# Local attention with the values as standing factor and the turned weights streamed

**Profile.** One profiled execution on the slowest core, in us unless ns is written; L12 is line 12 of the kernel. 1 busy time (PEld: TensorE's weight loads), 2 busy tenths in 40 slices (PEclk: granted clock), 3 DMA queues, 4 the chain that ended last, 5 costly groups with the idle time before them and its releaser, 6 DMA issues. The chain is left out here.

```text
span 4233.9 us, 72373 instructions; the slowest of 8 cores (4207.4 to 4233.9 us)
## 1 busy us (share of the span) xinstructions
PE 3237.8 (76%) x25292; PEld 1904.0 (45%) x25292; DVE 2946.9 (70%) x4608; ACT 2138.5 (51%) x4223; POOL 2271.8 (54%) x2277
## 2 busy tenths in 40 slices
PE   5476778595788754995577989989898989688676
PEld 2122223361222222662335756657576756444565
DVE  5899993456999666544557858767686868366664
ACT  3533343244555411663116867767676767422364
POOL 0398891040899210671137848858485858322543
PEclk8699899797677765997788999999999999877687
DMA  1195470000322000003203323323232323200221
GB/s 46 27 122 108 109 116 27 11 1 8 109 100 100 16 0 15 8 1 110 70 5 118 105 77 106 99 93 105 95 108 91 101 90 102 72 8 1 72 80 45
DMA packets 126827, 283.27 MB, mean 67 GB/s; under 512 B 22119, under 2 KB 39855, under 8 KB 124290
## 3 DMA queue, kind: packets, MB, share of 16 engines
q1 hardware_dynamic: 125506, 275.50, 23.6%
q0 software_dynamic: 960, 3.15, 0.3%
HBM read 216.44 MB, written 62.14 MB: 66 GB/s over the span
## 5 line engine op out<-in xcount | busy, mean ns | idle before, releaser
L2211 POOL TENSOR_TENSOR L_ffn_l_t<-L_ffn_l_t 128x512 f32<-128x512 f32 x364 | 465.6, 1279 | 161.3 <-DVE L_ffn_l_t L2515 161.2
L482 PE MATMUL L_attn_Y<-L_attn_hC,ident 128*128 128x512 f32 x768 | 478.1, 738 | 2.0 <-DVE L_attn_xc L660 2.0
L503 ACT ACTIVATE L_attn_dA<-L_attn_dt,L_attn_A 128x512 f32<-128x512 f32 x384 | 265.6, 692 | 409.4 <-DVE L_attn_h L636 408.5
L2217 POOL TENSOR_TENSOR L_ffn_l_t<-L_ffn_l_t,L_ffn_l_rn 128x512 f32<-128x512 f32 x364 | 379.7, 1043 | 55.2 <-POOL L_ffn_l_rn L2213 2.8
L474 PE MATMUL L_attn_Cb<-L_attn_parts,L_attn_pick 64*128 64x512 f32 x256 | 151.5, 592 | 234.0 <-DVE L_attn_hC L644 191.5
L550 POOL TENSOR_TENSOR L_attn_dBx<-L_attn_dtx,L_attn_BS 128x512 f32<-128x512 f32 x256 | 317.6, 1270 | 11.8 <-DVE L_attn_h L636 7.4
L474 PEld LDWEIGHTS L_attn_Cb<-L_attn_parts,L_attn_pick 64*128 64x128 f32 x256 | 55.1, 215 | 495.1 <-DVE L_attn_hC L644 422.4
L2397 ACT ACTIVATE L_ffn_l_sq<-L_ffn_l_A 128x512 f32<-128x512 f32 x364 | 213.0, 585 | 105.5 <-PE L_ffn_l_A L2265 104.5
L2513 DVE TENSOR_TENSOR L_ffn_l_t<-L_ffn_l_A,L_ffn_tabs_in 128x512 f32<-128x512 f32 x364 | 245.1, 673 | 25.7 <-ACT L_ffn_l_sq L2397 25.3
L2515 DVE TENSOR_TENSOR L_ffn_l_t<-L_ffn_l_A,L_ffn_tabs_in 128x512 f32<-128x512 f32 x364 | 247.9, 681 | 17.3 <-POOL L_ffn_l_t L2211 17.2
L2525 DVE TENSOR_REDUCE L_ffn_l_top<-L_ffn_l_S 128x8 f32<-128x512 f32 (+4 forms) x172 | 111.8, 650 | 201.1 <-PE L_ffn_l_S L2307 200.7
(11 more groups left out here) (422 smaller groups left out, 8696.9 us busy)
## 6 DMA issues: line engine op xcount, KB each, us to landing
L_ffn_vb<-L_ffn_v_rows SPq DMA_DIRECT2D x552, 128.0 KB, 2.9
L_attn_BS<-L_attn_BC_rows SPq DMA_DIRECT2D x128, 512.0 KB, 4.0
L_ffn_v_rows<-L_ffn_l_vt SPq DMA_DIRECT2D x84, 512.0 KB, 2.7
L_attn_CS<-L_attn_BC_rows SPq DMA_DIRECT2D x64, 256.0 KB, 5.2
L_ffn_vb<-L_ffn_v_rows SPq DMA_DIRECT2D x48, 192.0 KB, 2.9
L_ffn_l_wqkv<-in_L_ffn_wqkv SPq DMA_DIRECT2D x5, 1536.0 KB, 8.6
L_ffn_v_rows<-L_ffn_l_vt SPq DMA_DIRECT2D x20, 256.0 KB, 2.2
L_ffn_tabs_in<-in_L_ffn_tabs SPq DMA_DIRECT2D x8, 512.0 KB, 5.4
```

Source lines behind the costliest of these rows:

```text
L482: nc.tensor.matmul(Y[o][:, half(s)], chip.ident[:, :], hC[:, k % HC, :], start=state(s) == 0, stop=state(s) == NS - 1).then_inc(Y_ps, 1)
L503: nc.scalar.activation(dA[k % DA][:, :], dt[:, o, span(s)], ACT.Exp, scale=A[:, o, state(s):state(s) + 1]).then_inc(dA_in, 1)
L2211: nc.gpsimd.tensor_tensor(here, here, t2[:, g % 2, :, :, :], ALU.add).then_inc(sum_in, 1)
L2217: nc.gpsimd.tensor_tensor(flat, flat, rn[:, g % GRING, :].unsqueeze(2).broadcast_to([P, GH, HD]), ALU.mult).then_inc(final_in, 1)
```

**Starting point.**

- time, median of 3 runs (lowest to highest): 4268.94 us (4231.96 to 4323.04)
- profiled execution, its time and its span: 4235.75 us, 4233.9 us
- granted TensorE clock, mean by core: 0.864 to 0.872
- TensorE matmul busy: 3237.8 us, 76%
- VectorE busy: 2946.9 us, 70%
- ScalarE busy: 2138.5 us, 51%
- GpSimd busy: 2271.8 us, 54%

**Reference program.**

```python
def local_attention(q, k, v):
    ...
    bk, bv = (look_around(bk), look_around(bv))   # the block before and the block itself
    sim = jnp.einsum('bhwid,bhwjd->bhwij', bq, bk)
    mask = (i < j) | (i > j + WINDOW) | (j == -1)
    sim = jnp.where(mask, -jnp.finfo(sim.dtype).max, sim)
    attn = jax.nn.softmax(sim, axis=-1)
    out = jnp.einsum('bhwij,bhwjd->bhwid', attn, bv)
    return out.reshape(b, h, n, d)
...
o = local_attention(q, k, v)
x = x + o.transpose(0, 2, 1, 3).reshape(b, n, INNER) @ wo
```

**Modification.** The mix swaps its factors: the values of a sub-block stand (64 or 96 keys by 64 dimensions) and the transposed weights are streamed (32 queries at a time), so that dimensions come out on partitions. The first head of a pair writes partitions 0 to 63 and the second 64 to 127. The copy of the output to SBUF (`ob`) and the transposes back are gone, and the second eviction reads bank `O` in tick 4. Scores and transposes of the weights move ahead of the value projection on TensorE, and on ScalarE the values' eviction moves behind that of the weights.

```diff
-    TURN, MIX, KEEP_OUT, TURN_OUT = 2, 3, 4, 5
+    TURN, MIX, OUT_AT = 2, 3, 4
...
-                need(pe, ob_in, n)
-                for i in range(2 * count // GRP):
-                    for g, (s, f) in enumerate(quads):
-                        slot = (n // UPB * NJ + block_of(s)) % VRING * 4 + s % 4
-                        if stack:
-                            v = vb[:, slot, :, (f + i) * HD:(f + i + 1) * HD]
-                            out = O[g * SUB:(g + 1) * SUB, i * P:(i + 1) * P].rearrange("q (r d) -> q r d", r=2)
-                        else:
-                            v = vb[0:KN, slot, 0, (2 * f + i) * HD:(2 * f + i + 1) * HD]
-                            out = O[g * SUB:(g + 1) * SUB, i * HD:(i + 1) * HD]
-                        mm = nc.tensor.matmul(out, pT[0:KR, n % 2, i, g * SUB:(g + 1) * SUB], v, start=True, stop=True)
+                need(pe, o_in, n)
+                for i in range(count):
+                    for r in range(2):
+                        for g, (s, f) in enumerate(quads):
+                            slot = (n // UPB * NJ + block_of(s)) % VRING * 4 + s % 4
+                            if stack:
+                                keys = slice(r * KN, (r + 1) * KN)
+                                v, weights = vb[keys, slot, r, (f + i) * HD:(f + i + 1) * HD], pT[keys, n % 2, i, g * SUB:(g + 1) * SUB]
+                            else:
+                                head = 2 * (f + i) + r
+                                v, weights = vb[0:KN, slot, 0, head * HD:(head + 1) * HD], pT[0:KN, n % 2, 2 * i + r, g * SUB:(g + 1) * SUB]
+                            mm = nc.tensor.matmul(O[r * HD:(r + 1) * HD, i * P + g * SUB:i * P + (g + 1) * SUB], v, weights, start=True, stop=True)
                 mm.then_inc(av_ps, 1)
-
-
-            def turn_out(n):
-                _, count, rows = unit(n)
-                pe.wait_ge(ob_in, n + 1)
-                wait_for_PT(("o", n))
-                for i in range(count):
-                    mm = nc.tensor.transpose(PT[:, i * P:i * P + rows], ob[0:rows, n % 2, i * P:(i + 1) * P], chip.ident[0:rows, 0:rows])
-                mm.then_inc(ot_ps, 1)
...
-                if at - TURN_OUT in unit_at:
-                    turn_out(unit_at[at - TURN_OUT])
-                if at in values_at:
-                    values(values_at[at])
                 if at in unit_at:
                     scores(unit_at[at])
                 if at - TURN in unit_at:
                     turn(unit_at[at - TURN])
+                if at in values_at:
+                    values(values_at[at])
...
-            def keep_out(n):
-                _, count, rows = unit(n)
-                act.wait_ge(av_ps, n + 1)
-                need(act, ot_ps, n - 1)
-                nc.scalar.activation(ob[0:rows, n % 2, 0:count * P], O[0:rows, 0:count * P], ACT.Copy).then_inc(ob_in, 1)
-
             def outputs(n):
...
-                act.wait_ge(ot_ps, n + 1)
+                act.wait_ge(av_ps, n + 1)
```

More of the change, by code:

```diff
@@ L2110, in local_attention @@
     outs += [(BATCH - 1, n_q - late if n_q - late >= SUB else 0, n_q, NU)]
-    out_at = {tick_of[outs[j][3] - 1] + TURN_OUT: j for j in range(len(outs))}
+    out_at = {tick_of[outs[j][3] - 1] + OUT_AT: j for j in range(len(outs))}
     norm_at = {}
     for b in range(BATCH - 1):
-        done = tick_of[(b + 1) * UPB - 1] + TURN_OUT
+        done = tick_of[(b + 1) * UPB - 1] + OUT_AT
         for later, part in ((2, "lay out"), (2, "mean"), (3, "centre"), (4, "square"), (4, "variance"), (5, "root")):
@@ L2118, in local_attention @@
     FILL_AT = 1
-    TICKS = max([tick_of[-1] + TURN_OUT + 2] + [at + 1 for at, _ in norm_at])
-    through_W, through_PT = [], []
+    TICKS = max([tick_of[-1] + OUT_AT + 2] + [at + 1 for at, _ in norm_at])
+    through_W = []
     for at in range(TICKS):
@@ L2129, in local_attention @@
             through_W.append(("o", out_at[at]))
-        if at - TURN_OUT in unit_at:
-            through_PT.append(("o", unit_at[at - TURN_OUT]))
-        if at - TURN in unit_at:
-            through_PT.append(("p", unit_at[at - TURN]))
     before = {item: through_W[k - 1] if k else None for k, item in enumerate(through_W)}
-    before_PT = {item: through_PT[k - 1] if k else None for k, item in enumerate(through_PT)}
     w_high, w_low, wo, vb = t["w_high"], t["w_low"], t["wo"], t["vb"]
@@ L2145, in local_attention @@
         pT = sbuf(ctx, nc, f"{tag}_pT", [P, 2, 4, P])
-        ob = sbuf(ctx, nc, f"{tag}_ob", [P, 2, UH * HD])
         oT = chip.x[:, 0:PAIRS * n_q].rearrange("p (i q) -> p i q", i=PAIRS)
@@ L2151, in local_attention @@
         (hb_in, late_in, v_ps, v_in, proj_ps, t1_in, t2_in, sq_in, ssq_in, ln_in, rn_in, cap_in, sum_in, final_in, t_ps, turned,
-         s_ps, max_in, sub_in, exp_in, tot_in, rec_in, pt_ps, pt_in, av_ps, weighed, ob_in, ot_ps, o_in, wo_ps, x_in, h_high_in, h_low_in,
+         s_ps, max_in, sub_in, exp_in, tot_in, rec_in, pt_ps, pt_in, av_ps, weighed, o_in, wo_ps, x_in, h_high_in, h_low_in,
          laid_a, laid_d, mean_ps, centred, squared, var_ps, logged, root_in, scaled, normed, v_stored, *v_loaded) = sems
@@ L2183, in turned_back @@
             first = quads[0][0] * SUB - first_q
-            view = PT[:, 0:count * P].rearrange("p (i q) -> p i q", i=count)[:, :, 0:F * rows].rearrange("p i (f q) -> p f i q", f=F)
+            view = O[:, 0:count * P].rearrange("p (i q) -> p i q", i=count)[:, :, 0:F * rows].rearrange("p i (f q) -> p f i q", f=F)
             return F, slice(max(first, 0), first + rows), view[:, :, :, max(-first, 0):rows]
@@ L2253, in wait_for_W @@
                     pe.wait_ge(logged, i + 1)
[L2255 to L2260, removed]
             def product(out, b, tokens, columns):
@@ L2314, in turn @@
                 pe.wait_ge(weighed, n + 1)
-                wait_for_PT(("p", n))
+                need(pe, pt_in, n)
                 for i in range(2 * count // GRP):
@@ L2483, in _ @@
                     inverse_root(norm_at[at, "root"])
-                if at - KEEP_OUT in unit_at:
-                    keep_out(unit_at[at - KEEP_OUT])
+                if at - OUT_AT in unit_at:
+                    outputs(unit_at[at - OUT_AT])
                 if at < NG:
@@ L2489, in _ @@
                     fill_last()
[L2490 to L2493, removed]
                 if (at, "lay out") in norm_at:
@@ L2781, in local_stack @@
                   ("hb_in late_in v_ps v_in proj_ps t1_in t2_in sq_in ssq_in ln_in rn_in cap_in sum_in final_in t_ps turned "
-                   "s_ps max_in sub_in exp_in tot_in rec_in pt_ps pt_in av_ps weighed ob_in ot_ps o_in wo_ps x_in h_high_in h_low_in "
+                   "s_ps max_in sub_in exp_in tot_in rec_in pt_ps pt_in av_ps weighed o_in wo_ps x_in h_high_in h_low_in "
                    "laid_a laid_d mean_ps centred squared var_ps logged root_in scaled normed v_stored v_load0 v_load1 v_load2 v_load3").split()]
```

**Predicted.** TensorE was taken to set the pace in the local-attention stretches. New mix 344 us, less 259 us for turning back and old mix, less 15 us of tails: +70 us on 4268.94 us, 4340 us, between 4205 and 4530 us.

**Outcome.** The kernel now needs 2.2% more time.

| | before | changed |
|---|---|---|
| time, median | 4295.99 us (4 runs) | 4352.3 us (4 runs) |
| ratio, 95% interval | | 1.022 (1.0118 to 1.0321) |
| profiled execution's span | 4233.9 us | 4362.1 us |
| TensorE matmul busy | 3237.8 us | 3429.9 us |
| ScalarE busy | 2138.5 us | 2085.1 us |

The ratio leaves out executions in which one die ran slower than the other, which both kernels have; the medians in the table hold such runs. The change costs about 2%, and its interval reaches from 1.2% to 3.2%. Of the 128 us between the two profiled spans some 20 us are not the change's: from the last mix of the 16 heads to the first of the 8 heads, where nothing changed, core 3 before took 365.1 us and core 5 after took 385.4 us, at a granted clock of 0.81 in part of it, while core 3 of the same execution took 366.4 us.

A forecast was written before the change was run, and what follows sets the result against it.

The forecast's parts named there:

- TensorE sets the pace: Local-attention stretches: TensorE, 184.78 of 200 us busy, sets the pace, so work added or removed reaches the end nearly whole.
- The turning back: Transposes of the mix's output on TensorE: removing them saves 88.7 us of transposes behind 18.3 us of idle.
- One tick less of every layer's tail: End of each layer: one tick removed, estimated at 2 us for eight layers, about 15 us.
- The new mix costs 39 ns a record: Mix on TensorE: 8832 records of 32 moving columns at an estimated 39 ns each, 344 us.
- The strongest way to the other side: Mix on TensorE: two halves run side by side, about 20 ns a record, 4172 us; faster by over 2% had chance 0.15.

**Why the time came out as forecast, and where the steps missed.**

The forecast was 4340 us, 70 us or 1.6% slower than the 4269 us then known. The change made the kernel 2.2% slower (1.2 to 3.2%), a median of 4352 us. That the two times lie so near is partly luck: in the runs beside the experiments from which its ratios are taken, the kernel before took 4231 to 4255 us, mostly below 4240, so 4269 us was some 30 us too high a start, and the changed kernel's 4337 to 4364 us are about 100 us more and not 70. The main cause is the weight load of the new mix. With the values standing, each call loads 64 weight columns to stream only 32, and loads of 36.9 ns follow one another without a break: a full unit's mix went from 1.08 to 2.47 us of which 2.36 us are loads. With 32 weight columns instead of 64, same calls and same streams (half of the output's dimensions left out), the mix fell to 1.51 us and the kernel to 4203 us, while halving the streams to 16 columns (half of the output's queries left out) left the mix at 2.46 us.

- *TensorE sets the pace, so what is added or removed reaches the end nearly whole.* Only in part. From the old mix to the new, both without the turning back, TensorE's busy time rose by 205 us and the span by 153 us; and what was removed gained nothing in the steady stretches. In those stretches of the kernel before, a full unit came every 6.26 us, which is GpSimd's round (1.04 us of weighing and twice 1.28 + 0.23 + 1.04 us, with small gaps). TensorE was close behind it. The forecast had read 184.78 against 136.40 busy us in 200 us, an average that also holds stretches where GpSimd has no unit to weigh. With the old mix and no turning back the period stayed at 6.26 us; with the change TensorE needed 7.17 us and passed GpSimd.
- *The turning back is worth 88.7 us of transposes and 18.3 us of idle time, 107 us.* This is the term that was most mis-sized. Left out alone, with the old mix in its place and the output left with queries on partitions, it brought about 62 us (64.6 us between the profiled spans): four transposes show as 0.60 us busy but the next matmul starts 0.35 us after their start, so TensorE's busy time fell by 49 us only. The idle time fell by 15 us, near the forecast, but not in the steady stretches, where GpSimd's round did not get shorter.
- *One tick less of every layer's tail, 15 us.* It is inside those 62 us and was not measured by itself.
- *The new mix costs 39 ns a record, 344 us.* The size was met, 39.5 ns and 348.6 us in the stack of 16 heads, against 152.1 us for the old mix. The reason was not: the estimate lay between 44 ns for records that wait for each other on one part of the array (27 ns of streaming and a fixed 17 ns) and less for some overlap. Streaming has no part in it. The Trainium skill, "TensorE: Matmul & The Clock Gate", section "LDWEIGHTS (loading the stationary operand)", has the load's time grow with the number of weight columns. The runs agree: 36.9 ns with 64 columns and 21.9 ns with 32. By the page's formula 64 columns would take an estimated 53 ns; the measurement decides.
- *Left out of the sum.* The mix of the stack of 8 heads went from 18.5 to 43.8 us, 25 us that the sum did not have; little of it reached the time, as that stack's mixes reached over 180.1 us before and 178.0 us after (core 3 of both). The granted clock in the stack of 16 heads fell from 0.99 to 0.96, which is worth some 10 to 30 us by the kernel that streamed 44 columns under the same loads. Against both stood that the longer mix filled idle time of TensorE: from the old mix to the new, both without the turning back, TensorE's busy time rose by 205 us (1637 to 1842) and its idle time fell by 51 us, which leaves the 153 us between spans of 4169 us (core 2) and 4323 us (core 3).
- *The strongest way to the other side, that the halves run side by side at 20 ns a record, 4172 us.* Even with the calls of the two halves taken in turn a record came to 30 to 33 ns, and the kernel took 4280 us, still 0.8% slower than the kernel before.

So the sum of +70 us was made of -122 us for the turning back and the tails and +192 us for the new mix in place of the old, and the profiled spans have -65 us and +153 us, together +89 us from 4234 to 4323 us. Two misses of opposite sign, 57 and 39 us, cancelled in good part, and the high start covered the rest.

**What to carry to other kernels.**

Before the factors of a small matmul are swapped, price both sides: the weight columns that each record loads and the columns that it streams. Where the loads are longer than the streams, as here with 64 weight columns for 32 streamed (36.9 ns a load), the record costs its load and dropping work elsewhere has to pay for that; calls that alternate between parts of the array win some of it back (2.47 to 2.06 us here). Look at the period of a steady stretch and at each engine's round in it before calling an engine the bound, because shares over 200 us hid that GpSimd went round without a wait in the steady stretches, and take a transpose's price from the spacing of starts and not from its busy time.

**What the runs showed of the hardware.**

- Four 128 by 128 float32 transposes show as 0.60 us busy, and the next matmul started 0.35 us after their start; with 95.6 us of such transposes left out (and 6.7 us of others put in) TensorE's busy time fell by 49 us.
- A float32 weight load took 36.9 ns a record with 64 columns and 21.9 ns with 32 when eight follow one another on the same part of the array, and 30.3 ns with 64 when the part changed after every two.
- Streams of 16, 32 and 44 columns under loads of 64 took the same time, 2.46, 2.47 and 2.48 us for 64 records.
- The granted clock can fall while the matmuls show as busy without a gap: 1.00 over 17 us in which TensorE was busy throughout, with 16-column streams under 64-column loads, then 0.57 over the next 3.5 us. Over 2230 to 3600 us it was 0.99 before the change, and 0.98, 0.96 and 0.92 with 44, 32 and 16 columns. With 32 it was 1.00 over the 225 us of the first layer's mixes and 0.83 over the 30 us behind them, where it stayed at 1.00 with 44. How the chip comes to it these runs do not show.
